# One block of padding rows, zero transfers in the first pairs, row-end padding beside the chunk tables

### What is the reference?

```python
x = x + xattn(ctx, ctx, layernorm(x))            # 4 weights 256x256, softmax over 77
h = rms_norm(layernorm(x), norm_w)
rw, sel = top_k(softmax(h @ Wg.T), 2); rw = rw / sum(rw)
# the rows of each (batch, expert) are gathered in order: xe
q = swish(xe @ Wq.T); k = swish(xe @ Wk[e].T); v = xe @ Wv[e].T
g = log_sigmoid(xe @ Wf[e].T) / 8; slot = 1 - exp(g)
o = gsa_chunk(q, k, v, slot, g)                   # states hk, hv carried from chunk to chunk
out = sum over the two experts of o * rw, back at the token's place
x = x + rms_norm(out, gnorm_w) @ Wo.T
```

### Which lines change?

Spare chunks all read one block of 128 padding rows, so seven of eight block writes go. The eight zero transfers of 1 MB each are issued two at a time after the loads of pairs 1 to 4 instead of one at a time after those of pairs 4 to 11. `PDI`, the row ends, is computed first and has its own signal, so SyncE writes the padding at the experts' row ends while VectorE makes the other tables. SyncE loads the first table entry ahead of its waits for the end of the first stage. That wait no longer goes through 44 semaphores of the pairs, on any engine.

```diff
--- before.py
+++ after.py
@@ -69,14 +69,6 @@
     return min(count, 2 * NG) if isinstance(count, int) else count
 
 
-PAIR_ENDS = (("attn_ps", 2), ("bn1", 2), ("bn2", 2), ("cbcn", 1), ("ce", 1), ("comb", 2), ("d21", 1), ("kq", 1),
...
-
-
 def xattn_gsa_moe(nc, x, ctxT, wk, wq, wv, woT, bqc, bvc, bo, nwc, wqgT, wfkvT, gwc, fwoT, out):
     with ExitStack() as ctx:
         def sb(name, shape, dt=F32):
@@ -88,7 +80,7 @@
             for n in names:
                 S[n] = ctx.enter_context(nc.semaphore(n))
 
-        rows_d = nc.dram_tensor("rows_d", [PADROW + E * P, RW], F32).ap()
+        rows_d = nc.dram_tensor("rows_d", [PADROW + P, RW], F32).ap()
         exp_d = nc.dram_tensor("exp_d", [NOUT, D], F32).ap()
 
         ps = ctx.enter_context(nc.psum_tensor("ps", [P, 8, 512], F32))
@@ -247,8 +239,6 @@
 
         def phase_a_over(eng):
 
-            for name, count in PAIR_ENDS:
-                eng.wait_ge(S[name], count * NG)
             eng.wait_ge(S["base"], 1)
             for u in range(3):
                 eng.wait_ge(S[f"d_scat{u}"], 128 * len(range(u, NG, 3)))
@@ -283,8 +273,7 @@
 
             for m in range(NG):
                 load(m)
-                if 4 <= m < 4 + B * T // (8 * P):
-                    r = m - 4
+                for r in range(2 * m - 2, 2 * m) if 1 <= m <= B * T // (16 * P) else ():
                     sp.wait_ge(S["zero"], 4)
                     sp.dma_start(exp_d[r * 8 * P:(r + 1) * 8 * P, :].rearrange("(p r) d -> p (r d)", p=P),
                                  wtmp[:, :, :, :].rearrange("p i k d -> p (i k d)")).then_inc(S["d_zero"], 16)
@@ -292,16 +281,13 @@
             sp.dma_start(gcol[:, :], gwc).then_inc(S["d_w2"], 16)
             sp.dma_start(GW[:, :, :], fwoT.rearrange("(k p) n -> p k n", p=P)).then_inc(S["d_w2"], 16)
             sp.wait_ge(S["zero"], 3)
-            for i in range(E):
-                sp.dma_start(rows_d[PADROW + i * P:PADROW + (i + 1) * P, :], PADR[:, :]).then_inc(S["d_pad"], 16)
+            sp.dma_start(rows_d[PADROW:PADROW + P, :], PADR[:, :]).then_inc(S["d_pad"], 16)
 
             sp.wait_ge(S["tables"], 1)
             for e in range(E):
                 r = sp.value_load(PDI[0:1, e:e + 1], min_val=0, max_val=PADROW)
                 sp.dma_start(rows_d[bass.ds(r, P), :], PADR[:, :]).then_inc(S["d_padw"], 16)
-            sp.wait_ge(S["d_pad"], 16 * E)
-            sp.wait_ge(S["d_padw"], 16 * E)
-            phase_a_over(sp)
+            sp.wait_ge(S["tables"], 2)
             used, added = sp.alloc_register("used"), sp.alloc_register("added")
 
             def row(c, u):
@@ -312,7 +298,11 @@
                     sp.reg_add(used, c, -1)
                     sp.reg_mul(added, used, 3)
                     nu, na = used, added
-                r = sp.value_load(RTI[0:1, bass.ds(c, 1)], min_val=0, max_val=PADROW + (E - 1) * P)
+                r = sp.value_load(RTI[0:1, bass.ds(c, 1)], min_val=0, max_val=PADROW)
+                if isinstance(c, int) and c == 0:
+                    sp.wait_ge(S["d_pad"], 16)
+                    sp.wait_ge(S["d_padw"], 16 * E)
+                    phase_a_over(sp)
                 wait(sp, S["xT_ps"], nu)
                 wait(sp, S["seg"], nu)
                 wait(sp, S["seg2"], nu)
@@ -509,7 +499,7 @@
 
             phase_a_over(g)
             g.wait_ge(S["d_zero"], 16 * (B * T // (8 * P) + 1))
-            g.wait_ge(S["tables"], 1)
+            g.wait_ge(S["tables"], 2)
             g.wait_ge(S["segl"], 1)
             g.wait_ge(S["ef"], 1)
             g.wait_ge(S["states0"], 3)
@@ -674,7 +664,7 @@
             pe.wait_ge(S["macc"], 2 * NG)
             pe.wait_ge(S["slot"], 3 * NG)
             mm(ps[:, 3, 0:E], ones[:, :], MACC[:, 0, 0, :], start=True, stop=True).then_inc(S["base"], 1)
-            pe.wait_ge(S["tables"], 1)
+            pe.wait_ge(S["tables"], 2)
             pe.wait_ge(S["csel"], 4)
             pe.wait_ge(S["foldw"], NG)
             pe.wait_ge(S["states0"], 3)
@@ -1258,10 +1248,10 @@
             tab = [0]
             dve.wait_ge(S["base"], 1)
             dve.wait_ge(S["slot"], 3 * NG)
+            V.tensor_copy(PDI[:, :], ps[:, 3, 0:E]).then_inc(S["tables"], 1)
             step(V.tensor_tensor(PDF[:, :], ps[:, 3, 0:E], eoff[:, :], ALU.subtract))
             settle()
             step(V.tensor_scalar(CNTI[:, :], PDF[:, :], float(P - 1), None, ALU.add))
-            step(V.tensor_copy(PDI[:, :], ps[:, 3, 0:E]))
             settle()
             step(V.tensor_scalar(NCI[:, :], CNTI[:, :], 7, None, ALU.arith_shift_right))
             settle()
@@ -1285,7 +1275,7 @@
                 step(V.scalar_tensor_tensor(out=RTAB[:, :], in0=GE[:, e, :], scalar=COEF[:, e:e + 1],
                                             in1=RTAB[:, :], op0=ALU.mult, op1=ALU.add))
                 settle()
-            step(V.tensor_copy(RTI[:, :], RTAB[:, :]))
+            step(V.tensor_scalar(RTI[:, :], RTAB[:, :], float(PADROW), None, ALU.min))
             step(V.tensor_scalar(ECOLB[:, :], ECOL[:, :], float(B), None, ALU.mult))
             step(V.tensor_scalar(ETI[:, :], ECOL[:, :], float(E - 1), None, ALU.min))
             settle()
```

### Where does the old version spend its time?

The page is one execution under the profiler, slowest core; times in us unless marked ns, Lnnn a source line. Parts: engine busy times, 40 slices in busy tenths (PEclk is TensorE's granted clock), DMA queues, the critical chain, the costliest instruction groups (busy, mean ns, idle before and its releaser), DMA issues.

```text
span 1657.8 us, 44768 instructions
## 1 busy us (share of the span) xinstructions
PE 1579.7 (95%) x11915; PEld 1313.5 (79%) x11916; DVE 1203.2 (73%) x3341; ACT 1043.4 (63%) x2621; POOL 1036.4 (63%) x2341
## 2 busy tenths in 40 slices
PE   7999971999999999999999999999999999999889
PEld 6888860788888888888888888888888888888777
DVE  5999863677777777777777777777777777777633
ACT  3888770666666666666666666666666666666455
POOL 2477774566666666666666666666666666666633
PEclk9999995999999999999999999999999999999989
DMA  5697744122222222222222222222222222222266
GB/s 171 210 343 269 274 154 179 33 39 48 38 44 42 38 48 38 41 45 38 47 38 40 46 38 46 40 38 48 38 45 41 38 48 38 41 45 38 30 193 216
DMA packets 73420, 136.17 MB, mean 82 GB/s; under 512 B 9377, under 2 KB 30497, under 8 KB 72353
## 3 DMA queue, kind: packets, MB, share of 16 engines
q1 hardware_dynamic: 39088, 75.74, 15.7%
q0 software_dynamic: 29680, 51.53, 15.1%
q10 hardware_dynamic: 4608, 8.39, 1.3%
HBM read 62.97 MB, written 72.65 MB: 82 GB/s over the span
## 4 chain that ended last, share of the span: by engine, by line
PE 91%; POOL 3%; DMA 2%; issue 1%; DVE 1%; SPq 1%; ACT 1%; DVEq 0%; POOLq 0%; ACTq 0%
PE ps L806 14%; PE ps L533 14%; PE ps L757 8%; PE ps L776 6%; PE ps L797 6%; PE ps L741 5%; PE ps L794 5%; PE ps L732 5%; PE ps L773 4%; PE ps L783 4%; PE ps L749 4%; PE ps L833 3%; PE ps L785 3%; PE ps L647 1%; PE ps L628 1%
## 5 line engine op out<-in xcount | busy, mean ns | idle before, releaser
L479 POOL DMA_INDIRECT exp_d<-OV,IDO x135 | 229.3, 1698 | 58.6 <-issue 48.9
L806 PE MATMUL ps<-W,XT 128*128 x540 | 263.2, 610 | 1.0 <-ACT XT L972 0.9
L966 ACT ACTIVATE SG<-LS 128x256 f32<-128x256 f32 x135 | 56.3, 417 | 200.7 <-DVE LS L1397 200.7
L453 POOL TENSOR_TENSOR FAC<-EF 128x2 f32<-128x2 f32 x135 | 26.6, 197 | 227.3 <-ACT EF L980 227.3
L1380 DVE SCALAR_TENSOR_TENSOR ST<-SP_,CONT,ps 64x256 f32<-64x256 f32 x270 | 129.5, 480 | 51.8 <-PE ps L732 47.5
L757 PE MATMUL ps<-W,XT 128*128 x540 | 152.9, 406 | 0.0
L797 PE MATMUL ps<-KV,TM 128*128 128x64 f32 x1080 | 151.1, 263 | 0.0
L776 PE MATMUL ps<-SIN,AM 128*128 128x64 f32 x1080 | 150.3, 262 | 0.0
L994 ACT ACTIVATE SP_<-ST,FAC 128x256 f32<-128x256 f32 x270 | 122.5, 501 | 37.3 <-PE ps L797 37.1
L806 PEld LDWEIGHTS ps<-W,XT 128*128 128x128 f32 x540 | 92.8, 192 | 66.5 <-issue 66.5
L797 PEld LDWEIGHTS ps<-KV,TM 128*128 128x128 f32 x1080 | 143.2, 193 | 0.0
(11 more groups left out here) (236 smaller groups left out, 4672.2 us busy)
## 6 DMA issues: line engine op xcount, KB each, us to landing
X<-rows_d SPq DMA_DIRECT2D x135, 258.0 KB, 2.7
X<-in_x SPq DMA_DIRECT2D x32, 256.0 KB, 5.5
exp_d<-wtmp SPq DMA_DIRECT2D x8, 1024.0 KB
W<-exp_d SPq DMA_DIRECT2D x32, 256.0 KB, 2.7
out<-W ACTq DMA_DIRECT2D x32, 256.0 KB, 2.5
W<-in_wfkvT SPq DMA_DIRECT2D x8, 768.0 KB, 6.9
rows_d<-PADR SPq DMA_DIRECT2D x16, 258.0 KB, 2.5
CTX<-in_ctxT SPq DMA_DIRECT2D x16, 154.0 KB, 3.5
```

Source lines behind the costliest of these rows:

```text
L479: g.indirect_dma_start(exp_d, bass.IndirectOffsetOnAxis(ap=IDO[:, w, :], axis=0), OV[:, w, :], None, compute_op=ALU.add).then_inc(S[f"d_o{ ...
L806: last = mm(ps[:, 6, :], XT[:, w, k, :], W[:, k, bass.ds(e * (3 * D), 2 * D)], start=(k == 0), stop=(k == KT - 1))
```

### How long did it take before?

| what | us |
|---|---|
| time, median of 3 runs (1659.86 to 1662.4) | 1661.67 |
| time of the profiled execution | 1659.59 |
| span of the profiled execution | 1657.8 |
| `wtmp`'s memset, the source of the zeros, starts (takes 1.80) | 15.53 |
| context load of the third pair issued / its first use on TensorE (L665) | 9.94 / 26.95 |
| L665 in three successive passes of the pair pipeline starts | 60.63 / 73.88 / 87.03 |
| the eight writes of padding blocks (L296) issued, from / for | 187.13 / 7.94 |
| one scatter of rows on GpSimd (L405, L418), and the gap behind it | 0.96 + 0.30 |

### What happened to the run time?

Run time went down by 0.76%.

The changed kernel takes 1647.97 us (median, 1647.32 to 1648.78), beside 1660.76 us for the kernel before measured with it: ratio 0.9924, 95% interval 0.9912 to 0.9936, so 12.8 us or 0.76% faster. The span of the profiled execution fell from 1657.8 to 1645.6 us.

The account below looks back on a forecast made before the run. The chunk loop fills most of the span and keeps its work; the change acts in the pair stage and passage. Sum: 1661.67 - 6.1 (passage) - 4.5 (padding) - 1 (zeros) + 1.5 (start-up) = 1651.6 us, range 1645 to 1658.

Parts of the forecast that it names:

- The row-end writes can start at the row counts: Passage to the chunks: writes started at 260.57 are issued by about 270, first load waits for scatters alone, 7.1 us gained.
- Writing them beside the scatters: Passage to the chunks: 2 MB beside GpSimd's scatters is 6 us of traffic, mostly hidden, delaying the last landing 1 us.
- The burst of padding blocks: Pair stage: without seven of eight blocks a pass of 18.35 us returns to 13.16; 5.2 us, of which 4.5 counted.
- The zero transfers leave the stretch of scatters: Pair stage: zero transfers no longer run in the stretch in which rows are scattered; a gain of 1 us.
- The zeros in the first pairs: Start-up: third pair's loads queue behind 2 MB, 6.1 us, so the context lands near its use; 1.5 us lost.
- The 44 waits: End of the first stage: dropping them is worth nothing beyond the other terms, as they are met long before.
- The fear that each of the first four pairs waits out its 2 MB of zeros: Start-up, strongest way to slower: 4 x 6.1 = 24.4 us in place of 1.5, giving 1674.5 us; chance of slower 0.04.

### Why was the prediction right, and which step of it failed?

The forecast was 1651.6 us with a range of 1645 to 1658; measured were 1647.97 us, a gain of 12.8 us where 10.1 had been forecast. The main cause is that traffic of SyncE's queue no longer stands in the way of two things: the first chunk's load (6.7 us: with the row-end writes held back until all tables were made, the changed kernel took 1654.66 us) and the scatters of the pair stage (4.3 us: with eight padding blocks written in one burst again it took 1652.27 us). Moving the zero transfers gave a further 1.5 us by the times (1649.43 us with them moved back) and 0.9 us by the passes of the trace. The three add up to 12.5 of the 12.8 us. In what follows the base matmul is TensorE's last work of the pair stage, from which the row counts come, and the drain is the time in which the last three pairs leave the pipeline.

- The row-end writes can start at the row counts and end before the scatters, which opens 7.1 us: right. The changed kernel's first load is issued at 270.35 us, 0.01 us after VectorE is released by the last scatter. With the row-end writes held back it went out 7.38 us after that release.
- Writing them beside the scatters delays the last landing by 1 us: right by the run that differs in this alone. From the base matmul to the release of VectorE by the last scatter it took 16.74 us in the changed kernel and 15.66 us with the row-end writes held back, so the delay is 1.08 us. Against the kernel before it seems to be only 0.26 us, as there the release came after 16.48 us; but in the kernel before without the 44 waits it came after 15.63. The four profiled runs with early writes lie between 16.59 and 16.76. Why the last scatter landed late in the profile of the kernel before is open. In the 11 us of these writes the DMA engines moved 337 GB/s, less than the 363 GB/s beside the long pass of the kernel before.
- Together these two were to give 6.1 us, and the stretch from base matmul to first load shrank by 6.83: 6.3 by the early writes and 0.54 because SyncE reads the first table entry ahead of its waits. The forecast had no term for the latter.
- The burst of padding blocks makes a scatter land late (8.27 us after its issue) and stretches a pass from 13.16 to 18.35 us; without seven of them it goes, less some of it in the drain: right in kind and nearly in size, 4.3 us where 4.5 were forecast. The reason given for taking 4.5 and not 5.2 is not borne out. With the burst put back the pass grew by 4.05 us only, and the drain was not shorter: it took 36.75, 38.38 and 39.58 us in the three profiled runs with the burst and 37.86 to 38.38 in the four without it. The burst is the cause, and not the bytes wherever they are put: the same eight blocks, one behind each of eight pairs, took 1648.63 us, level with the changed kernel. Whether it needs the last weight loads beside it was not tested.
- The zero transfers leave the stretch of scatters for a gain of 1 us: right, 0.9 us by the passes.
- The zeros in the first pairs hold up the third pair's loads and cost 1.5 us of start-up: this is the term that was mis-sized most. The queueing was there, and it cost TensorE 0.4 us. The changed kernel's chain of waits (start, duration, what; L655 is where TensorE uses the context):

```profile
19.72 6.54 DMA CTX<-in_ctxT
26.26 0.04 issue
26.31 1.32 PE ps L655 x8
```

The third pair's context is issued at 19.72 instead of 9.94 us and lands at 26.26. TensorE waited 0.4 us for it, and 0.2 us in each of the three other profiled runs with early zeros; in the three with late ones it did not wait for it. The load had had nearly 10 us in hand, and the transfers used up that and little more. This term makes up 1.1 us of the 2.7 us by which the forecast was short. Even so the matmuls of L637 (L647 before), of which each pass has one group, start 0.37 us sooner in the first pass than in the kernel before (44.72 beside 45.09). That looks like luck and not like the change: the 16 matmuls with which TensorE begins, over before the first zero transfer is issued, took 5.34 us beside 6.38, and between 5.34 and 6.75 us in the seven profiled runs.
- The 44 waits are worth nothing: right in the sum. The kernel before without them took 1660.16 us beside 1660.03. They do take SyncE 1.3 to 1.4 us, but it goes through them while its last row-end write is landing.

The fear that each of the first four pairs waits out its 2 MB of zeros, 24 us, did not come about: no pass of the first ten is longer than 13.26 us, so the loads behind the third pair's had the time in hand.

### What carries over to other kernels?

Where one queue's wait list ends a stage, ask which of its entries could have been started on an earlier input: here one small vector result, taken out of the tables and given its own signal, was worth 6.7 of 1661 us. Filler traffic is not free because no one waits for it. A burst of it beside scatters that gate buffer reuse cost 4.3 us, and the same bytes spread over the stage cost nothing that could be measured. Zero transfers sent in the start-up, where loads have slack, cost 0.4 us at most.

### What did the runs show of the hardware that was not expected?

By the changed kernel's issues and landings, a scatter of 128 rows landed 2.8 us (median) after its issue between 200 and 215 us, where little else was moved, 3.9 us between 100 and 120 us, and 4.2 us beside the row-end writes (255 to 270 us). Even in this kernel one of those issued between 184 and 200 us took 7.6 us, beside the last weight loads and the one padding block, and nothing waited for it; the kernel before has no such landings on record for single scatters, so its 8.27 us is that of the chain alone. Taking out 44 waits in a row on semaphores met long before shortened SyncE's stretch by 0.12 us only, as the 1.3 to 1.4 us that they took, some 30 ns each, lay within the 2.45 us in which its last write landed. TensorE's granted clock was 0.50 in the passage, the lower of its two levels, where it does nothing for 19 us in the changed kernel and nearly 26 before, and the first four projection matmuls of the chunk stage (L806, L796 in the changed kernel) took 3.8 us in both kernels, against 1.94 us for the same four later: the shorter pause spared none of that.
